# Forty-two unread products at four waits of TensorE in the prologue of a four-layer graph network

## The edit

`hold_clock` waits until the high part of the layer 0 weight is there and then issues a number of products of 128 rows and 256 columns on it into a bank whose next use starts over. The second helper first waits for the adjacency flag that TensorE otherwise waits for later. They are called with 6, 12, 14 and 10 products.

```diff
+            def hold_clock(bank, products):
+
+                pe.wait_ge(c["direct_hi"], 1)
+                for j in range(products):
+                    pe.matmul(bank[:, 0:D], w0[0][:, 0, 0:P], w0[0][:, 1, :], start=True, stop=True,
+                              skip_group_check=True)
+
+            def hold_clock_after_flag(products):
+
+                pe.wait_ge(c["adj_flag"], 1)
+                hold_clock(pR[1], products)
...
-                    x1_to_T(0, 1); l1_relation(0, 0); l1_turn_rel(0, 0); l1_y(0, 1); l0_turn(1, 0); l1_out(0, 0)
+                    x1_to_T(0, 1); hold_clock(pR[1], 10); l1_relation(0, 0); l1_turn_rel(0, 0); l1_y(0, 1); l0_turn(1, 0); l1_out(0, 0)
...
-            l0_s2_rows(0, 1); l0_turn(0, 0); turn_matrix("u3"); l0_attend(0, 0); l0_turn(0, 1); l0_project(0, 0)
-            l0_attend(0, 1); turn_flags(); turn_matrix("w4"); l0_project(0, 1); x1_to_T(0, 0); turn_matrix("w34")
+            l0_s2_rows(0, 1); hold_clock(pF[1], 6); l0_turn(0, 0); turn_matrix("u3")
+            hold_clock(pF[1], 12); l0_attend(0, 0); l0_turn(0, 1); l0_project(0, 0)
+            l0_attend(0, 1); turn_flags(); turn_matrix("w4"); l0_project(0, 1)
+            hold_clock_after_flag(14); x1_to_T(0, 0); turn_matrix("w34")
```

## The program it belongs to

```python
# layer 0, graph attention
h = x @ W; s1 = h @ a[:F]; s2 = h @ a[F:]
e = leaky_relu(s1[:, :, None] + s2[:, None, :], 0.2) * adj
x = layernorm(x + elu(softmax(e) @ h + beta * h))
# layer 1
q, k, v = x @ Wq.T, x @ Wk.T, x @ Wv.T
rel = adj.T * (q @ k.T); rel = rel / norm(rel, axis=2)
x = layernorm(x + rel @ v)
# layer 2: d = adj.sum(1) ** -0.5
x = layernorm(x + (adj * d[:, None] * d[None, :]) @ (x @ W2) + bias)
# layer 3, gated, three steps from h = x
a = concat(adj @ h, adj @ h)
z = sigmoid(lin(a, w3) + lin(h, u3)); r = sigmoid(lin(a, w4) + lin(h, u3))
h = (1 - z) * h + z * tanh(lin(a, w5) + lin(r * h, u5))
x = layernorm(x + h)
```

## Where the time went without the edit

| what | value |
|---|---|
| time, median of three runs | 1282.88 us |
| profiled execution: its own time; its span | 1283.48 us; 1281.7 us |
| TensorE products busy, of the span | 1242.1 us, 97% |
| VectorE; ScalarE busy | 1032.5 us; 893.9 us |
| TensorE on the chain that ended last | 92% |
| granted clock, 22 to 24 us; 24 to 26; 27 to 28 | 0.50; 0.50; 1.00 |
| granted clock, 38 to 40 us; 40 to 41; 41 to 47; 47 to 48 | 1.00; 0.76; 0.50; 0.82 |
| TensorE's wait before the attention block at 23.32 us | 2.15 us, for VectorE's low part |
| its wait before the turn at 37.71 us | 2.42 us, for ScalarE's norm |
| its wait before the relation block at 44.43 us | 1.67 us, for VectorE's low part |

### One profiled run, no edit

The page is one execution under the profiler, slowest core; times in us unless marked ns, Lnnn a source line. Parts: engine busy times, 40 slices in busy tenths (PEclk is TensorE's granted clock), DMA queues, the critical chain, the costliest instruction groups (busy, mean ns, idle before and its releaser), DMA issues.

```text
span 1281.7 us, 29343 instructions
## 1 busy us (share of the span) xinstructions
PE 1242.1 (97%) x10473; PEld 1232.3 (96%) x10473; DVE 1032.5 (81%) x2469; ACT 893.9 (70%) x2027; POOL 413.7 (32%) x714
## 2 busy tenths in 40 slices
PE   4799999999999999999999999999999999999996
PEld 3699999999999999999999999999999999999996
DVE  6888888768888888888887888888887888877864
ACT  4677777666767777686676767677677776776664
POOL 1342332422342323425223342333324233333310
PEclk8899999999999999999999999999999999999999
DMA  4000010000000000001000000000000001000001
GB/s 148 18 26 5 14 35 9 26 18 18 34 18 16 16 33 16 16 16 32 17 16 16 33 16 16 16 33 16 16 33 16 16 16 33 25 1 18 34 2 35
DMA packets 27141, 30.09 MB, mean 23 GB/s; under 512 B 3280, under 2 KB 22224, under 8 KB 27088
## 3 DMA queue, kind: packets, MB, share of 16 engines
q1 hardware_dynamic: 27088, 29.37, 7.1%
HBM read 12.59 MB, written 8.39 MB: 16 GB/s over the span
## 4 chain that ended last, share of the span: by engine, by line
PE 92%; DVE 4%; ACT 2%; issue 1%; DMA 1%; POOL 0%; SPq 0%; ACTq 0%; DVEq 0%; POOLq 0%
PE gates L345 21%; PE relation L345 19%; PE aggregate L345 17%; PE gates L521 7%; PE aggregate L550 7%; PE attention L345 7%; PE aggregate L364 4%; PE aggregate L557 3%; PE gates L528 3%; PE relation L364 2%; PE attention L364 1%; PE attention L423 1%; DMA arow<-in_L_gnn_a_dram 0%; DVE hv L1388 0%; ACT X L850 0%
## 5 line engine op out<-in xcount | busy, mean ns | idle before, releaser
L345 PE MATMUL gates<-aT_hi,w_hi 128*128 128x256 f32 x768 | 218.3, 284 | 0.2
L345 PE MATMUL gates<-aT_lo,w_hi 128*128 128x256 f32 x768 | 214.4, 279 | 0.0
L345 PE MATMUL gates<-aT_hi,w_lo 128*128 128x256 f32 x768 | 214.4, 279 | 0.0
L1627 POOL TENSOR_TENSOR ln<-mv,minus_one 128x2 f32<-128x2 f32 x128 | 43.1, 337 | 431.5 <-DVE mv L1231 431.5
L345 PEld LDWEIGHTS gates<-aT_hi,w_hi 128*128 128x128 f32 x768 | 144.4, 188 | 1.6 <-issue 1.0
L345 PEld LDWEIGHTS gates<-aT_lo,w_hi 128*128 128x128 f32 x768 | 144.5, 188 | 0.0
L345 PEld LDWEIGHTS gates<-aT_hi,w_lo 128*128 128x128 f32 x768 | 144.3, 188 | 0.0
L928 ACT ACTIVATE tr<-gates,br 128x256 f32<-128x256 f32 x192 | 81.1, 479 | 75.8 <-PE gates L345 75.8
L850 ACT ACTIVATE X<-Y,ln 128x256 f32<-128x256 f32 x128 | 69.9, 597 | 59.3 <-POOL ln L1632 59.0
L345 PE MATMUL aggregate<-aT_hi,w_hi 128*128 128x256 f32 x384 | 109.9, 286 | 0.0
L1618 POOL TENSOR_TENSOR hN_lo<-XH,hN_hi 128x512 fp32r<-128x512 f32 x32 | 45.6, 1424 | 191.6 <-ACT hN_hi L779 191.6
(11 more groups left out here) (197 smaller groups left out, 4626.6 us busy)
## 6 DMA issues: line engine op xcount, KB each, us to landing
X<-in_x_dram SPq DMA_DIRECT2D x32, 256.0 KB, 2.9
XR<-XH SPq DMA_DIRECT2D x32, 256.0 KB, 2.3
out_dram<-YO SPq DMA_DIRECT2D x32, 256.0 KB, 2.8
tz<-in_L_gnn_w_w_dram SPq DMA_DIRECT2D x1, 512.0 KB, 6.8
tr<-in_L_gnn_w_w_dram SPq DMA_DIRECT2D x1, 512.0 KB, 7.6
rh<-in_L_gnn_w_w_dram SPq DMA_DIRECT2D x1, 512.0 KB, 7.6
hv<-in_L_gnn_W_dram SPq DMA_DIRECT2D x1, 256.0 KB, 2.8
arow<-in_L_gnn_a_dram SPq DMA_DIRECT2D x2, 128.0 KB, 4.3
```

The costliest lines, as they stand in the source:

```text
L345: mm = pe.matmul(o, l, r, start=start and j == 0, stop=stop and j == len(terms) - 1, skip_group_check=True)
L1627: pool.tensor_tensor(small[:, 2, :], means[:, :, 0], minus_one[:, :], ALU.mult).then_inc(ready, 1)
```

## A guess before measuring

It took the kernel as latency bound before 80 us, with two half-clock blocks on the chain, and TensorE bound after. Gains of 1.25 + 0.8 - 0.1 = 1.95 us gave 1281.0 us, range 1279.9 to 1282.6.

## Measured

New time over old: 0.9981, so close to no change.

The kernel takes 1280.43 us (median of 22 runs, 1279.76 to 1283.92) against 1283.07 us for the kernel before on the same chips (22 runs, 1281.19 to 1285.28). The ratio is 0.9981, 95% interval 0.9975 to 0.9987: about 2.4 us faster. The profiled execution took 1281.10 us, its span is 1279.3 us, 2.4 us under that of before.

What follows compares the result with a forecast made beforehand.

Steps and rivals of the forecast that it cites:

- within 0.2% of before: Whole kernel: time within 0.2% of the kernel before, chance 0.74; faster by over 0.2% had 0.21, slower 0.05.
- the stretch in which TensorE has no more waits passes the gain on whole: From 80 us on: TensorE products run one behind the other, so moving the start moves the end by as much.
- the products fit into the waits: At 0.14 us each: six need 0.8 of 1.12 us, twelve 1.7 of 2.15, fourteen 1.9 of 2.42.
- The gain at the first block at half clock: Block at 23.32 us: 2.91 us falls to 1.66, gaining 1.25 us, which VectorE passes on, also to the next load.
- The gain at the second: Block at 44.43 us: gains 1.25 us itself, but 0.8 remain as the low part waits for VectorE's masked maximum.
- The low part: Behind the second block: starts only when VectorE ends the next group's masked maximum, 47.17 us instead of 48.00.
- The ways to the other side: Whole kernel: clock not held, products at 0.24 us, near 1285.0 us; milder, 1281.5 to 1282.5 us.
- only one of the two slow stretches went: Stretches at about 20 to 26.6 and 40.5 to 47.3 us: only one goes, kernel at 1281.5 to 1282.5 us.
- a new slow stretch behind the wait that has no products: The 1.67 us wait before the second block, without fillers: a new slow stretch opens, kernel at 1281.5 to 1282.5 us.
- added products that run at half clock past their wait: At 0.24 us each, the twelve and the ten overrun their waits by 0.7 and 1.6 us; kernel near 1285.0 us.

Runs made afterwards that it cites:

- the second trace of the change: The whole change run once more, unchanged, against the kernel before: 1281.11 us, ratio 0.9979 (0.9970 to 0.9988).

## Review

### Why the prediction was right, and where it was off

The forecast was 1281.0 us (1279.9 to 1282.6), most likely within 0.2% of before, a little faster. Measured were 1280.43 us and a ratio of 0.9981 (0.9975 to 0.9987). That the ratio fell on the inner side of 0.2% was close: the mark lies inside the interval.

**The main cause: TensorE's clock is held at full speed through the prologue, and the 1200 us behind it start that much sooner.** Before, the granted clock was 0.50 from about 20 to 27 us and 41 to 47 us; with the 42 products it was 1.00 from 18 to 80 us, a block of twelve products took 1.67 us where it had taken 2.91, and the stretch in which TensorE has no more waits began 66.70 us after TensorE's first instruction instead of 69.77. With one product in each of the four calls instead of 6, 12, 14 and 10, the clock fell again (0.50 from 24 to 32 us and from 40 to 48 us in its trace) and the ratio was 0.9996 (0.9987 to 1.0005): the calls with their waits don't bring the gain, the work does, though a small share of the calls isn't excluded.

**The mean granted clock over the whole execution fits this in all runs.** It was 0.987 to 0.995 in 54 executions of the kernel before (median 0.991), 0.989 to 0.995 in the 11 with one product in each call, and 0.994 to 0.998 in 33 of the kernel after (median 0.997). Among those of before alone, the 22 with 0.990 or less have a median of 1284.2 us and the ten with 0.995 have 1282.5 us. It is a rough measure, for the clock falls at the end of the kernel too: from 1260 to 1278 us it averaged 0.95 in the trace of before and 0.82 in that of after.

**That the stretch in which TensorE has no more waits passes the gain on whole: right.** From 48.84 us of before up to that stretch the gain stayed 3.0 to 3.1 us, and the stretch with the end took 1203.2 us before and 1203.5 after.

**That the products fit into the waits: right.** Behind the six, the twelve and the fourteen, 0.41, 1.39 and 0.25 us of their waits were left. The ten were said to cost 0.0 to 0.2 us; without them the relation block started 0.1 us sooner, and the ratio stayed 0.9981.

**The gain at the first block at half clock, the attention block, 1.25 us: right.** At TensorE's second projection block (33.63 us in the trace of before), ten microseconds later, 1.17 us had arrived.

**The gain at the second, relation's value block (44.43 us in the trace of before), 0.8 us: too small, and the term that was mis-sized.** By the pair of traces, one of before and one of after, 1.93 us had been gained when that block started, 0.76 more than at the second projection block, and 3.04 when VectorE took its result: 1.87 us where 0.8 had been forecast. The forecast looked at two slow blocks on the chain and passed over the one between them, which makes the right operand of the relation (40.16 us) and ran at half clock too. In that trace the load of the next input hid it: VectorE used the data 3.55 us after the load was issued, 0.65 of them idle, and its work then went on without a gap to the low part of the block's result. With the six and the twelve alone, that very block ran at half clock (2.78 us) on the chain, and the kernel kept a ratio of 0.9987.

The other traces show what the block and the load do. From the block's start to that of the value block it was 3.50 to 3.52 us in the five traces with the block at full clock, and VectorE used the data 2.81 to 2.83 us after the issue in all of them. With one product in each call the load was as short (2.82 us) and the block slow, and it was 4.40 us. In the trace of before and in that of the six and the twelve the load was long (3.55 and 3.47 us) and the block slow, and it was 4.27 us. So the shorter load alone doesn't give the 0.76 us, the block at full clock is needed. Whether that would be enough behind a long load, no trace shows. The long load came with and without added products, so its length isn't a part of the change.

The low part had been said to gain 0.8 us at most, for VectorE would be busy with a masked maximum until then, but that maximum had moved ahead too (it started at 47.00 us before and at 45.32 after), and 1.1 us were gained.

**What the forecast took for fixed, and isn't: when the clock falls.** It read the two slow stretches off one trace and priced them as if each execution had them. Four traces (of before, of the fourteen and the ten, of the fourteen, and of one product in each call) have at most two products more ahead of the first fall, and TensorE's first instruction at 8.3 to 8.8 us. In them the clock fell at 20.0, 22.0, 22.5 and 22.4 us and came back at 26.9, 32.2, 25.9 and 32.6 us (worked out from the mean clock of the windows around). The Trainium skill (TensorE: Matmul & The Clock Gate, part 1, "What's actually happening") says that the window over which the clock gate's monitor looks is free-running and doesn't start anew with a kernel, and that the point at which the clock comes up therefore varies from run to run. The traces agree that such points vary; that the window is what moves the falls, no run here shows. So one pair of traces (3.07 us up to the stretch without waits) isn't the measure of the change: over all runs it gained 2.4 us, against 1.95 forecast. That 1.95 lies nearer to the 2.4 us of all runs than to the 3.07 of the pair is in part luck, for nothing in the forecast allowed for this spread.

**The ways to the other side that the forecast named exist, but in parts of the change only.** It had said that the time would be 1281.5 to 1282.5 us if only one of the two slow stretches went: with the six and the twelve alone it was 1281.81 us, with the fourteen alone 1281.93 us. It had also named a new slow stretch behind the wait that has no products, and added products that run at half clock past their wait: both are in the trace with the fourteen and the ten alone, with the clock at 0.50 from 46 to 49 us, the ten 2.03 us on the chain, and a ratio of 1.0001 (0.9992 to 1.0010). With the fourteen alone the ratio was 0.9987 (0.9978 to 0.9996).

**What stays open.** The six and the twelve alone and the fourteen alone each gave a ratio of 0.9987 and together, without the ten, 0.9981 where the two would multiply to 0.9974. The intervals are about 0.0009 to either side, so the runs don't tell overlap from chance. Nor do they say whether the ten always find the clock at half when the early products are missing, or that they are what lost the gain there; one trace shows them at half clock, and the two medians (1283.29 with, 1281.93 without) agree. Three executions of the whole change among 22 took 1282.01 to 1283.92 us, at mean clocks of 0.994 to 0.996; whether the clock fell in the prologue there wasn't seen, as they have no trace.

### What to carry to other kernels

Where a long saturated stretch follows a latency-bound start, look for blocks in the start whose products take much longer than usual (here 2.91 against 1.66 us for twelve) and read the granted clock beside them. Work that nobody reads, put into waits that TensorE has anyway, can pay if it ends before what is waited for; a filler that just ends with the wait is better left out, since at half clock it runs past it (here ten took 1.44 us at full clock and gave nothing, and 2.37 us at half, where in one trace the block behind them started 1.75 us after VectorE was ready). Take several executions before pricing such a stretch: one trace shows one of its positions.

### What the runs showed of the hardware

**The granted clock reads 1.00 at the start of a trace, also where TensorE runs slow.** In the second trace of the change four transposes at 16.84 us took 1.06 us, as four did at a granted 0.50 in the variant with the fourteen and the ten (at 46.45 us), while the window around them reads full clock:

```profile
16.00:18.00 2.00, 2.00 (x10) 1.71 (x8) 2.00 (x12) 1.59 (x6) 0.23 (x1) 1.00 1.00 187
```

In the first trace of the change the same four took 0.60 us, and eight float32 products ahead of them 2.62 us instead of 3.62. Four other transposes of this size, at 12.2 to 13.0 us, took 1.06 us in all eight traces, under a column of 1.00. So TensorE starts slow here, and comes to full speed at a time that, as estimated from these durations, varies by more than two microseconds. The Trainium skill (TensorE: Matmul & The Clock Gate, part 1, "What's actually happening") says that the gated clock is the default state and that activity releases it; the transposes at 16.84 us agree with it, the column doesn't. For the first microseconds of a kernel, durations of one form are the better clock.

**A short wait can be enough, and a longer one may do nothing.** Before, the clock fell at 20 us with waits of 1.12 and 0.59 us around that time. In the whole change it didn't fall around a wait of 1.86 us at 42.94 us, and with the fourteen and the ten alone it did, 1.4 us behind the same wait of 1.85 us. The length of one wait doesn't tell.
